# Mamba-style block on one core: the first row's front in another order, and the taps of the convolutions issued from ScalarE's queue

## The chip, the cores and the metric

The kernel runs on one core of a Trainium2 chip. The metric is the device time of one execution in microseconds, the median of the runs shown. Five engines work beside each other, each with its own instruction stream, and meet only at semaphores: TensorE (PE in the rows, its weight loads PEld), VectorE (DVE), ScalarE (ACT), GpSimd (POOL) and SyncE (SP), which only issues DMAs.

## What is computed

```python
def branch(x_in, z, conv_w, conv_b, xp_w, dt_w, dt_b, A_log, Dp):
    xc = silu(causal_depthwise_conv4(x_in, conv_w) + conv_b)
    dt, Bm, Cm = split(xc @ xp_w.T, [64, 80])
    dt = softplus(dt @ dt_w.T + dt_b)
    # h = exp(dt*A)*h + (dt*x)*B ;  y = sum_n h*C + D*x      over 512 steps, 16 states
    return ssm_scan(xc, dt, -exp(A_log), Bm, Cm, Dp) * silu(z)

x_in, z = split(layernorm(u) @ in_proj_w.T)            # u: 8 rows of 512 x 256, inner width 512
y = branch_fwd(x_in, z) + reverse(branch_bwd(reverse(x_in), reverse(z)))
x = u + layernorm(y @ out_proj_w.T)
x = x + layernorm((silu(layernorm(x) @ wg.T) * (layernorm(x) @ wu.T)) @ wd.T)
```

All of it is float32. wg, wu and wd are integers times 1/127.

## The kernel before, in words

The eight batch rows are worked off one after the other. A row has 2 directions x 16 states = 32 steps of 4 channel tiles (J = 4), so 128 **slots** (SLOTS, line 36). In each pair of slots ScalarE makes two decays (L590), GpSimd two drives (L530, dt*x times the row of B that a DMA spreads over all partitions, b_wide, L428), VectorE one scan over both tiles (L869); TensorE transposes the states (L714), and VectorE adds them up weighted with C (L893), one tile in four going over ScalarE (L604) and GpSimd (L549). ScalarE's decays live in a ring of four PSUM banks, so it can be at most two pairs ahead of the scan.

All other work is cut into **pieces** that are put between the slots by a planner, `place`: in_proj, conv_fwd and conv_bwd, x_proj, dt, z, c_t and d_term of the next row (NEXT), the output projections and the feed-forward part of the row before (TAIL). `place` gives every piece of TensorE a slot; `LAGS` says how many slots later an engine takes up its own part of the piece. Two PSUM banks in turn take what TensorE writes for pieces, and a fill has to wait until the fill before the last was read. The pieces of row 0 ahead of its first slot stand in the list `START` and are worked off one by one, with no scan beside them. `FIRST_ONLY` holds what else row 0 has to do inside its own slots, in the place of the list `LATER_ORDER` for later rows.

The convolution runs on TensorE. For this x_in (the first half of in_proj, 512 channels in four tiles j) goes from ScalarE's copy (L654) over SyncE's store (L467) to a DRAM tensor `x_rows` with three zeros of padding at both ends, and comes back as `x_taps`, four copies shifted by one step each (L453, four DMAs of 257.5 KB per tile: the piece `x_load`). conv_fwd and conv_bwd of tile j both read x_taps of tile j (L772), and ScalarE's Silu (L661) makes xc of it. x_in and x_taps have two buffers each: copy j waits for the store of j-2, and x_load j for conv_bwd j-2. x_proj 0 (forward) needs all four conv_fwd, x_proj 1 all four conv_bwd. SyncE stores the rows of B that x_proj gives (L479, b_rows) and loads them again as b_wide (L428).

SyncE issues, in this order: x, the weights (L431 to L447), the pads (L493, four DMAs of 6 KB with runs of 12 bytes) after `consts_made`, then what `walk` gives: first all pieces of START in order, then the slots. So the first `load_b` stands behind SyncE's part of the last piece of START, x_proj 1. ScalarE likewise: the decays of slot 0 come behind its part of that piece.

ScalarE has one function table at a time: Silu, softplus and exp need different ones, and each change is an ACT_TABLE_LOAD (L576, L661, L691).

Of the kernel before, what the change touches and what calls it, by code (L numbers as in the profile page):

```python
# [53 lines left out]
def several(name, whose, args, first=0):  # L54
    return [(name, k, whose, first) for k in args]
# [4 lines left out]
    [("norm_in", 0, HERE, 0)] + several("x_t", HERE, range(K_MODEL)) + several("in_proj", HERE, [0, 1]) + several("x_load", HERE, [0, 1])  # L60
    + several("in_proj", HERE, [2, 3]) + [("conv_fwd", 0, HERE, 0), ("conv_bwd", 0, HERE, 0), ("x_load", 2, HERE, 0),
                                          ("conv_fwd", 1, HERE, 0), ("conv_bwd", 1, HERE, 0), ("x_load", 3, HERE, 0),
                                          ("conv_fwd", 2, HERE, 0), ("conv_bwd", 2, HERE, 0), ("conv_fwd", 3, HERE, 0)]
    + [("x_proj", 0, HERE, 0), ("conv_bwd", J - 1, HERE, 0)]
    + [("dt_fwd", 0, HERE, 0), ("c_t", 0, HERE, 0)] + several("dt_fwd", HERE, range(1, J)) + [("x_proj", 1, HERE, 0)])

FIRST_ONLY = (
    [("c_t", 1, HERE, 2)]
# [22 lines left out]
    "sp": {"": (4, {"gate": 0, "z": 0, "down_proj": 6, "in_proj": 2, "x_load": 0})},  # L91
    "act": {"": (2, {"norm_x1": 4, "norm_in": 4, "x_t": 2, "conv_fwd": 2, "z": 2, "in_proj": 2})},
# [187 lines left out]
def build(nc, a, out):  # L280
    ctx = ExitStack()
    with ctx:
# [3 lines left out]
        def sem(name):  # L286
            return ctx.enter_context(nc.semaphore(name))
# [77 lines left out]
        x_taps_loaded = [sem(f"x_taps_loaded{k}") for k in range(2)]  # L365
# [36 lines left out]
        def _(sp):  # L402
# [46 lines left out]
            def load_taps(row, j):  # L449

                sp.wait_ge(x_rows_stored[j], row.count(16, 16))
                for k in range(D_CONV):
                    sp.dma_start(x_taps[k * CH:(k + 1) * CH, j % 2, :, :],  # L453
                                 x_rows[row.parity, j, :, k:k + L + PAD].rearrange("(g c) t -> c g t", c=CH)).then_inc(x_taps_loaded[j % 2], 16)

# [8 lines left out]
            def piece(row, name, arg, part):  # L464
                if name == "in_proj":
                    emptied(sp, row, ("in_proj", arg))
                    sp.dma_start(x_rows[row.parity, arg, :, PAD:PAD + L], x_in[:, arg % 2, :]).then_inc(x_rows_stored[arg], 16)  # L467
                if name == "x_load":
                    if row.first() and arg == 0:
                        sp.wait_ge(pads_stored, 16 * 4)  # L470
                    if arg >= 2:

                        sp.wait_ge(bank_filled, Fill(row, "conv_bwd", arg - 2).filled())
                    load_taps(row, arg)
                if name == "x_proj":
                    emptied(sp, row, ("x_proj", arg))


                    sp.dma_start(b_rows[row.parity, arg], proj[DT_RANK:DT_RANK + N_STATE, arg, :]).then_inc(b_stored[arg], 16)  # L479
                if name == "gate":  # L480
                    load_x1(row)
                if name == "z" and arg == 0 and not row.last():
                    load_x(row + 1)
                if name == "down_proj":
                    number = row.index()
                    emptied(sp, row, ("down_proj", arg))
                    sp.dma_start(out[bass.ds(number, 1), arg * 2 * P:(arg + 1) * 2 * P, :].rearrange("b (t p) d -> p (b t) d", p=P),
                                 x1[:, 2 * arg:2 * arg + 2, :]).then_inc(out_stored, 16)

            sp.wait_ge(consts_made, 1)  # L490
            for parity in range(2):
                for first in (0, PAD + L):
                    sp.dma_start(x_rows[parity, :, :, first:first + PAD].rearrange("j p c -> p j c"), zeros[:, :, :]).then_inc(pads_stored, 16)  # L493

# [5 lines left out]
        def _(pool):  # L500
# [5 lines left out]
            pool.memset(zeros[:, :, :], 0.0).then_inc(consts_made, 1)  # L506

# [59 lines left out]
        def _(act):  # L567
# [67 lines left out]

            def piece(row, name, arg, part):
                if name in ("norm_in", "norm_x1"):
# [12 lines left out]
                elif name == "in_proj":  # L650
                    if arg >= 2:
                        act.wait_ge(x_rows_stored[arg - 2], row.count(16, 16))
                    f, done = read_bank(row, name, arg)
                    act.activation(x_in[:, arg % 2, :], BANK(f), ACT.Copy).then_inc(done, 1)  # L654
# [46 lines left out]
        def _(pe):  # L701
# [32 lines left out]
            def piece(row, name, arg, chunk):  # L734
# [32 lines left out]
                elif name in ("conv_fwd", "conv_bwd"):  # L767

                    r = int(name == "conv_bwd")
                    pe.wait_ge(x_taps_loaded[arg % 2], row.count(16 * D_CONV * J // 2, 16 * D_CONV * (arg // 2 + 1)))  # L770
                    for g in range(GROUPS):
                        last = pe.matmul(banks[g * CH:(g + 1) * CH, f.bank, :], conv_taps[:, r, arg, g, :], x_taps[:, arg % 2, g, r * PAD:r * PAD + L],  # L772
                                         start=True, stop=True)
# [242 lines left out]
```

## Time and profile before

| | us |
|---|---|
| median of 3 runs | 1985.63 (1982.07 to 1987.02) |
| the profiled execution | 1986.45 |
| its span, first to last instruction | 1984.7 |
| DVE busy | 1788.8 (90%) |
| POOL busy | 1589.2 (80%) |
| PE busy | 1426.5 (72%) |
| ACT busy | 1397.8 (70%) |
| VectorE's scans, L869, x512 | 1168.3 busy, 85.4 idle before them |
| VectorE's sums, L893, x765 | 538.7 busy, 3.2 idle before them |
| DMA queues | 24.1% of 16 engines' span |

Busy time is time with an instruction on the engine; a wait is put down to what came last. In a row of the timeline stand the start, the duration, the engine and line, the operation with its output and inputs, how many like it follow each other (xN), and in brackets the idle time before it and who ended it. SPq marks the issue of a DMA, which is not its transfer.

### The profile page before, as it was taken

What the parts mean: (1) busy time and instruction counts of PE and PEld (TensorE: products, weight loads), DVE (VectorE), ACT (ScalarE), POOL (GpSimd) and SP (SyncE); (2) the same over time, 40 slices, a digit from 0 to 9 for tenths busy, and PEclk for the clock granted to TensorE, in tenths of its full rate; (3) what the DMA queues carried; (4) which work ended last, traced back from release to release, by engine and by line L of the source; (5) the groups of instructions that cost most, each with busy time, mean ns of one, the idle gap of its engine ahead of it and who ended that gap; (6) DMA issues with size and microseconds to landing.
All of it is one profiled execution on the core that took longest, in us unless ns stands there. A gap on an engine that the chain in (4) does not pass through costs nothing. (4 is left out here: it accounts for less than half of the span.)

```text
span 1984.7 us, 23836 instructions
## 1 busy us (share of the span) xinstructions
PE 1426.5 (72%) x6976; PEld 912.0 (46%) x6976; DVE 1788.8 (90%) x1792; ACT 1397.8 (70%) x2109; POOL 1589.2 (80%) x840
## 2 busy tenths in 40 slices
PE   4667667777768777777677777777777777776667
PEld 1343455454544545444454435445454444544554
DVE  4399999999999989899999999999999998999972
ACT  2578757858788596876968677785968769695432
POOL 0588998888988888788988889788898879888840
PEclk8778759998899988898989988999989999898658
DMA  8106111025111432116111151114311162111100
GB/s 213 50 27 152 42 54 48 33 74 120 49 45 38 104 82 64 38 33 153 51 49 38 53 135 54 43 37 98 89 56 42 37 146 59 38 35 45 44 17 11
DMA packets 81585, 128.65 MB, mean 65 GB/s; under 512 B 13490, under 2 KB 27058, under 8 KB 81460
## 3 DMA queue, kind: packets, MB, share of 16 engines
q1 hardware_dynamic: 81460, 127.14, 24.1%
q8 instruction: 59, 0.97, 0.2%
q14 instruction: 66, 0.54, 0.1%
HBM read 113.98 MB, written 13.13 MB: 64 GB/s over the span
## 5 line engine op out<-in xcount | busy, mean ns | idle before, releaser
L530 POOL TENSOR_TENSOR drive<-dtx,b_wide 128x1024 f32<-128x1024 f32 x512 | 1207.8, 2362 | 249.1 <-DVE h L869 196.1
L869 DVE TENSOR_TENSOR_SCAN h<-decay,drive 128x1024 f32<-128x1024 f32 x512 | 1168.3, 2282 | 85.4 <-issue 77.1
L714 PE MATMUL h_t<-ident,h 128*128 128x128 f32 x4096 | 672.3, 307 | 505.0 <-DVE acc L893 460.1
L714 PEld LDWEIGHTS h_t<-ident,h 128*128 128x128 f32 x4096 | 511.9, 157 | 825.1 <-DVE h L869 697.4
L590 ACT ACTIVATE decay<-dt,a_neg 128x511 f32<-128x511 f32 x1024 | 659.8, 680 | 173.4 <-DVE h L869 169.2
L893 DVE SCALAR_TENSOR_TENSOR acc<-h_t,c_nat,acc 128x512 f32<-128x512 f32 x765 | 538.7, 732 | 3.2 <-PE h_t L714 2.9
L549 POOL TENSOR_TENSOR acc<-acc,h_scaled 128x512 f32<-128x512 f32 x255 | 324.5, 1272 | 14.1 <-ACT h_scaled L604 11.3
L604 ACT ACTIVATE h_scaled<-h_t,c_nat 128x512 f32<-128x512 f32 x256 | 173.2, 677 | 123.4 <-PE h_t L714 114.1
L576 ACT ACT_TABLE_LOAD x188 | 241.2, 1283 | 3.3
L754 PE MATMUL banks<-normed_t,w_in 128*128 128x512 f32 x256 | 148.9, 706 | 1.3 <-ACT normed_t L649 0.8
L561 POOL TENSOR_TENSOR dtx<-dt,xc 128x512 f32<-128x512 f32 x64 | 81.5, 1275 | 66.5 <-ACT dt L684 66.5
L754 PE MATMUL banks<-normed_t,w_gate 128*128 128x512 f32 x192 | 97.9, 632 | 0.8 <-ACT normed_t L649 0.8
L754 PE MATMUL banks<-w_down,hidden 128*128 128x256 f32 x384 | 94.1, 385 | 0.9 <-DVE hidden L975 0.9
L772 PE MATMUL banks<-x_taps,conv_taps 128*32 128x512 f32 x512 | 81.4, 764 | 17.6 <-DMA x_taps<-x_rows 17.6
L754 PE MATMUL banks<-normed_t,w_up 128*128 128x512 f32 x192 | 92.9, 603 | 0.4
L754 PE MATMUL banks<-skip_diag,xc 128*128 128x128 f32 x512 | 77.1, 304 | 1.2 <-ACT c_nat L671 1.2
L754 PEld LDWEIGHTS banks<-skip_diag,xc 128*128 128x128 f32 x512 | 73.1, 220 | 6.5 <-issue 6.5
L754 PEld LDWEIGHTS banks<-normed_t,w_in 128*128 128x128 f32 x256 | 53.4, 230 | 44.7 <-issue 39.7
L754 PEld LDWEIGHTS banks<-w_down,hidden 128*128 128x128 f32 x384 | 69.6, 193 | 9.0 <-issue 1.7
L754 PE MATMUL banks<-proj,w_dt 97*128 97x512 f32 x128 | 69.1, 624 | 3.7 <-ACT z L691 2.0
L754 PE MATMUL banks<-w_out,hidden 128*128 128x256 f32 x256 | 64.5, 400 | 0.9 <-DVE hidden L947 0.9
L754 PE MATMUL banks<-xc,w_xproj 128*96 128x512 f32 x128 | 63.2, 612 | 0.8 <-ACT xc L661 0.8
(79 smaller groups left out, 793.0 us busy)
## 6 DMA issues: line engine op xcount, KB each, us to landing
b_wide<-b_rows SPq DMA_DIRECT2D x256, 256.0 KB, 3.2
x_taps<-x_rows SPq DMA_DIRECT2D x128, 257.5 KB, 5.6
x<-in_u SPq DMA_DIRECT2D x16, 512.0 KB, 5.0
x_rows<-x SPq DMA_DIRECT2D x32, 256.0 KB, 3.0
out<-x SPq DMA_DIRECT2D x16, 256.0 KB, 3.6
w_in<-in_in_proj_w SPq DMA_DIRECT2D x1, 1024.0 KB, 6.4
acc<-in_w_gate SPq DMA_DIRECT2D x1, 768.0 KB, 5.3
acc<-in_w_up SPq DMA_DIRECT2D x1, 768.0 KB, 6.8
```

The costliest lines, as they stand in the source:

```text
L530: pool.tensor_tensor(drive[:, at:at + 2, :], dtx[:, r, j:j + 2, :], b_wide[:, step % B_RING, :].unsqueeze(1).broadcast_to([P, 2, L]), ALU. ...
L549: pool.tensor_tensor(summed, summed, h_scaled[:, (STEPS * row.index() + step) % SCALED, :], ALU.add).then_inc(pool_acc_made, 1)
L561: pool.tensor_tensor(dtx[:, r, arg, :], dt[:, r, arg, :], xc[:, r, arg, :], ALU.mult).then_inc(dtx_made, 1)
L576: act.preload_act_table_set(TABLES[which])
L590: act.activation(decay[:, slot % RING, lo:lo + L - 1], dt[:, r, j, lo:lo + L - 1], ACT.Exp, scale=a_neg[:, r, j, n:n + 1]).then_inc(decay_ ...
L604: act.activation(h_scaled[:, (STEPS * row.index() + step) % SCALED, :], h_t[:, ON_POOL % 2, :], ACT.Copy, scale=c_nat[:, row.parity, r, ON ...
L714: last = pe.transpose(h_t[:, number % 2, j * P:(j + 1) * P], h[:, step % 2, j, t * P:(t + 1) * P], ident[:, :])
L754: last = pe.matmul(into, *pairs[k], start=(k == 0), stop=(k == len(pairs) - 1))
L772: last = pe.matmul(banks[g * CH:(g + 1) * CH, f.bank, :], conv_taps[:, r, arg, g, :], x_taps[:, arg % 2, g, r * PAD:r * PAD + L], start=Tr ...
L869: dve.tensor_tensor_scan(pair(h[:, step % 2], j), pair(decay, bank), pair(drive, slot % DRIVES), 0.0, ALU.mult, ALU.add).then_inc(scan_mad ...
L893: dve.scalar_tensor_tensor(out=summed, in0=h_t[:, number % 2, :], scalar=c, in1=summed, op0=ALU.mult, op1=ALU.add).then_inc(acc_made, 1)
```

## The change

Three things change, and what is computed stays the same.

- The four pad DMAs are issued by GpSimd instead of SyncE.
- Row 0: the order of START. All in_proj and x_load come first, then all conv_fwd, x_proj 0, all conv_bwd, dt_fwd. Copies 2 and 3 of in_proj go to `drive`, taps 2 and 3 to parts of `dtx` and `h`, so that in row 0 they wait for no earlier buffer. x_proj 1 leaves START and goes to FIRST_ONLY, ahead of c_t 1 and the dt_bwd.
- All rows: `load_taps`, four DMAs per tile, is issued by ScalarE instead of SyncE, with its waits. In the rows after the first it has the place that `x_load` has with lag 0 on ScalarE's list. There are four semaphores `x_taps_loaded` instead of two.

```diff
 START = (
-    [("norm_in", 0, HERE, 0)] + several("x_t", HERE, range(K_MODEL)) + several("in_proj", HERE, [0, 1]) + several("x_load", HERE, [0, 1])
-    + several("in_proj", HERE, [2, 3]) + [("conv_fwd", 0, HERE, 0), ("conv_bwd", 0, HERE, 0), ("x_load", 2, HERE, 0),
-                                          ("conv_fwd", 1, HERE, 0), ("conv_bwd", 1, HERE, 0), ("x_load", 3, HERE, 0),
-                                          ("conv_fwd", 2, HERE, 0), ("conv_bwd", 2, HERE, 0), ("conv_fwd", 3, HERE, 0)]
-    + [("x_proj", 0, HERE, 0), ("conv_bwd", J - 1, HERE, 0)]
-    + [("dt_fwd", 0, HERE, 0), ("c_t", 0, HERE, 0)] + several("dt_fwd", HERE, range(1, J)) + [("x_proj", 1, HERE, 0)])
+    [("norm_in", 0, HERE, 0)] + several("x_t", HERE, range(K_MODEL)) + several("in_proj", HERE, range(J)) + several("x_load", HERE, range(J))
+    + several("conv_fwd", HERE, range(J)) + [("x_proj", 0, HERE, 0)] + several("conv_bwd", HERE, range(J))
+    + [("dt_fwd", 0, HERE, 0), ("dt_fwd", 1, HERE, 0), ("c_t", 0, HERE, 0)] + several("dt_fwd", HERE, range(2, J)))
...
 FIRST_ONLY = (
-    [("c_t", 1, HERE, 2)]
+    [("x_proj", 1, HERE, 2), ("c_t", 1, HERE, 0)]
...
-    "sp": {"": (4, {"gate": 0, "z": 0, "down_proj": 6, "in_proj": 2, "x_load": 0})},
-    "act": {"": (2, {"norm_x1": 4, "norm_in": 4, "x_t": 2, "conv_fwd": 2, "z": 2, "in_proj": 2})},
+    "sp": {"": (4, {"gate": 0, "z": 0, "down_proj": 6, "in_proj": 2})},
+    "act": {"": (2, {"norm_x1": 4, "norm_in": 4, "x_t": 2, "conv_fwd": 2, "z": 2, "in_proj": 2, "x_load": 0})},
...
+        x_taps_first = {2: dtx[:, :, :, :].rearrange("p a j t -> p (a j t)")[:, 0:GROUPS * (L + PAD)],
+                        3: h[:, :, :, :].rearrange("p a j t -> p (a j t)")[:, H * D_MODEL:H * D_MODEL + GROUPS * (L + PAD)]}
+
+        def x_staged(row, j):
+            return drive[:, j, :] if row.first() and j >= 2 else x_in[:, j % 2, :]
+
+        def taps_of(row, j):
+            return x_taps_first[j].rearrange("p (g t) -> p g t", g=GROUPS) if row.first() and j >= 2 else x_taps[:, j % 2, :, :]
...
-            sp.wait_ge(consts_made, 1)
-            for parity in range(2):
-                for first in (0, PAD + L):
-                    sp.dma_start(x_rows[parity, :, :, first:first + PAD].rearrange("j p c -> p j c"), zeros[:, :, :]).then_inc(pads_stored, 16)
...
+            pool.wait_ge(consts_made, 1)
+            for parity in range(2):
+                for first in (0, PAD + L):
+                    pool.dma_start(x_rows[parity, :, :, first:first + PAD].rearrange("j p c -> p j c"), zeros[:, :, :]).then_inc(pads_stored, 16)
...
+            def load_taps(row, j):
+
+                if row.first() and j == 0:
+                    act.wait_ge(pads_stored, 16 * 4)
+                if j >= 2 and not row.first():
+
+                    act.wait_ge(bank_filled, Fill(row, "conv_bwd", j - 2).filled())
+                act.wait_ge(x_rows_stored[j], row.count(16, 16))
+                for k in range(D_CONV):
+                    act.dma_start(taps_of(row, j)[k * CH:(k + 1) * CH],
+                                  x_rows[row.parity, j, :, k:k + L + PAD].rearrange("(g c) t -> c g t", c=CH)).then_inc(x_taps_loaded[j], 16)
+
             def piece(row, name, arg, part):
+                if name == "x_load":
+                    load_taps(row, arg)
+                    return
...
-                    if arg >= 2:
+                    if arg >= 2 and not row.first():
                         act.wait_ge(x_rows_stored[arg - 2], row.count(16, 16))
```

## Rows read from the trace of the kernel before

**Rows 1.** The page, part 1: busy time, share of span, instructions.

```profile
PE 1426.5 (72%) x6976; PEld 912.0 (46%) x6976; DVE 1788.8 (90%) x1792; ACT 1397.8 (70%) x2109; POOL 1589.2 (80%) x840
```

**Rows 2.** Waits, 130 to 1850 us: us in total, times, longest.

```profile
DVE h L869 <- issue: 70.3, 64, 2.3
```

**Rows 3.** Timeline of SyncE's queue, 0 to 90 us: start, us, what.

```profile
13.81 6.59 SPq L493 DMA_DIRECT2D x_rows<-x  x4
20.44 1.48 SPq L467 DMA_DIRECT2D x_rows<-x  x2
25.85 3.87 SPq L453 DMA_DIRECT2D x_taps<-x_rows  x8
...
38.60 4.19 SPq L453 DMA_DIRECT2D x_taps<-x_rows  x8
60.15 10.40 SPq L479 DMA_DIRECT2D b_rows<-proj  x2
70.60 8.40 SPq L428 DMA_DIRECT2D b_wide<-b_rows  x4
```

**Rows 4.** DMA issues, 0 to 90 us: count, KB each, us to landing.

```profile
h<-in_w_down SPq DMA_DIRECT2D x1, 768.0 KB, 8.6
```

**Rows 5.** Timeline of all engines, 0 to 80 us.

```profile
1.44 0.11 POOL L506 MEMSET x<- 128x12 f32 x1
...
16.85 0.60 ACT L654 ACTIVATE x<-banks 128x512 f32<-128x512 f32 x1 [3.93 <-PE banks L754]
...
25.79 1.33 ACT L654 ACTIVATE x<-banks 128x512 f32<-128x512 f32 x2 [6.36 <-DMA x_rows<-x]
...
32.80 3.64 PE L772 MATMUL banks<-x_taps,conv_taps 128*32 128x512 f32 x16 [10.57 <-DMA x_taps<-x_rows]
...
45.89 3.64 PE L772 MATMUL banks<-x_taps,conv_taps 128*32 128x512 f32 x16 [4.88 <-DMA x_taps<-x_rows]
...
50.79 1.94 PE L772 MATMUL banks<-x_taps,conv_taps 128*32 128x512 f32 x8 [1.26 <-DMA x_taps<-x_rows]
...
53.52 5.97 PE L754 MATMUL banks<-xc,w_xproj 128*96 128x512 f32 x8 [0.80 <-ACT xc L661]
...
59.43 1.06 PE L772 MATMUL banks<-x_taps,conv_taps 128*32 128x512 f32 x8
59.53 0.59 ACT L666 ACTIVATE proj<-banks 96x512 f32<-96x512 f32 x1 [6.06 <-PE banks L754]
...
62.56 0.60 ACT L684 ACTIVATE dt<-banks 128x512 f32<-128x512 f32 x1
...
65.05 3.71 POOL L561 TENSOR_TENSOR dtx<-dt,xc 128x512 f32<-128x512 f32 x3 [0.54 <-ACT dt L684]
...
74.01 13.85 POOL L530 TENSOR_TENSOR drive<-dtx,b_wide 128x1024 f32<-128x1024 f32 x6 [5.26 <-issue]
...
76.48 2.29 DVE L869 TENSOR_TENSOR_SCAN h<-decay,drive 128x1024 f32<-128x1024 f32 x1 [3.45 <-POOL drive L530]
```

**Rows 6.** Timeline, 80 to 110 us, ScalarE and VectorE.

```profile
84.08 0.22 ACT L671 ACTIVATE c_nat<-banks 128x64 f32<-128x64 f32 x1 [3.97 <-DVE acc L888]
...
88.91 2.29 DVE L869 TENSOR_TENSOR_SCAN h<-decay,drive 128x1024 f32<-128x1024 f32 x1 [4.86 <-issue]
...
103.62 2.29 DVE L869 TENSOR_TENSOR_SCAN h<-decay,drive 128x1024 f32<-128x1024 f32 x1 [0.97 <-issue]
```

**Rows 7.** Timeline, convolution stretches of rows 3 and 4: SyncE, ScalarE, VectorE.

```profile
928.06 1.74 SPq L453 DMA_DIRECT2D x_taps<-x_rows  x4
...
930.33 1.28 ACT L576 ACT_TABLE_LOAD   x1
...
933.02 2.29 DVE L869 TENSOR_TENSOR_SCAN h<-decay,drive 128x1024 f32<-128x1024 f32 x1 [1.75 <-issue]
...
1160.52 2.73 SPq L453 DMA_DIRECT2D x_taps<-x_rows  x4
...
1162.82 1.28 ACT L576 ACT_TABLE_LOAD   x1
```

More of the change, by code:

```diff
@@ L364, in build @@
         x_rows_stored = [sem(f"x_rows_stored{j}") for j in range(J)]
-        x_taps_loaded = [sem(f"x_taps_loaded{k}") for k in range(2)]
+        x_taps_loaded = [sem(f"x_taps_loaded{j}") for j in range(J)]
         b_stored = [sem(f"b_stored{r}") for r in range(2)]
@@ L447, in _ @@
             sp.dma_start(down_i32.rearrange("p (i n) -> p i n", i=H), a["w_down"].rearrange("(i p) n -> p i n", p=P)).then_inc(w_int_loaded, 16)
[L449 to L454, printed above, removed]
             def unit(row, slot):
@@ L466, in piece @@
                     emptied(sp, row, ("in_proj", arg))
[L467 to L470, printed above, removed]
-                    if arg >= 2:
-                        sp.wait_ge(bank_filled, Fill(row, "conv_bwd", arg - 2).filled())
-                    load_taps(row, arg)
+                    sp.dma_start(x_rows[row.parity, arg, :, PAD:PAD + L], x_staged(row, arg)).then_inc(x_rows_stored[arg], 16)
                 if name == "x_proj":
@@ L650, in piece @@
                 elif name == "in_proj":
-                    if arg >= 2:
+                    if arg >= 2 and not row.first():
                         act.wait_ge(x_rows_stored[arg - 2], row.count(16, 16))
                     f, done = read_bank(row, name, arg)
-                    act.activation(x_in[:, arg % 2, :], BANK(f), ACT.Copy).then_inc(done, 1)
+                    act.activation(x_staged(row, arg), BANK(f), ACT.Copy).then_inc(done, 1)
                 elif name in ("conv_fwd", "conv_bwd"):
@@ L769, in piece @@
                     r = int(name == "conv_bwd")
-                    pe.wait_ge(x_taps_loaded[arg % 2], row.count(16 * D_CONV * J // 2, 16 * D_CONV * (arg // 2 + 1)))
+                    pe.wait_ge(x_taps_loaded[arg], row.count(16 * D_CONV, 16 * D_CONV))
                     for g in range(GROUPS):
-                        last = pe.matmul(banks[g * CH:(g + 1) * CH, f.bank, :], conv_taps[:, r, arg, g, :], x_taps[:, arg % 2, g, r * PAD:r * PAD + L],
+                        last = pe.matmul(banks[g * CH:(g + 1) * CH, f.bank, :], conv_taps[:, r, arg, g, :], taps_of(row, arg)[:, g, r * PAD:r * PAD + L],
                                          start=True, stop=True)
```

## The prediction

> **What bounds the kernel now.** I read the page first. VectorE is busy for 1788.8 of 1984.7 us, 90% of the span [rows 1]: its scans and accumulations are the work, and what is not VectorE's work is a place where it waits. So I looked for VectorE's idle time. Between 130 and 1850 us, about seven eighths of the run, the view of waits gives its scans only 70.3 us of idleness in 64 pieces [rows 2]. The big piece is at the start: the first scan begins at 76.48 us [rows 5], and between the scans of the first row one gap of 4.86 us follows [rows 6]. Everything ahead of the first scan is a serial front of row 0 that nothing covers, and a microsecond saved in it is a microsecond of the span.
>
> Then I followed the front through SyncE's queue and the other engines. SyncE issues the four stores of the pads from 13.81 to 20.40, and only then the store of x_in 0 [rows 3], though ScalarE had written it at 17.45 [rows 5]. ScalarE's copies 2 and 3 wait until 25.79 for that store to land [rows 5], the tap loads 0 and 1 are issued at 25.85, and loads 2 and 3 only from 38.60 [rows 3], behind conv_bwd 0 and 1. TensorE's convolutions start at 32.80, 45.89 (j=2) and 50.79 (conv_fwd 3), each as its taps land; x_proj 0 starts at 53.52 and its copy ends at 60.12 [rows 5]. Last, SyncE stands at the store of B for the backward direction until 70.55 and issues the first b_wide load at 70.60 [rows 3]; GpSimd multiplies from 74.01, the scan follows at 76.48 [rows 5].
>
> **The change in the front.** *Pads on GpSimd's queue.* Removed from SyncE: 6.59 us of issue ahead of the store of x_in 0. The store can go at 17.5. It still stands in the same queue behind w_down, issued just ahead of the pads, which takes 8.6 us to land [rows 4], that is until about 21.8. I add 1.2 us for 256 KB at the pace of the taps (below) and take 23.0. Bounds: 21.8, if it lands with w_down, and 25.8, if it lands as late as now. The gain here is 25.85 - 23.0 = 2.85 us. What GpSimd takes for its four issues no row shows. GpSimd has nothing to do until dt 0 is there after 62.56 [rows 5], so below the cost is nothing; above, the pads as GpSimd issues them may land later than 23.0, and then each microsecond is lost one for one. I take nothing, since the zeros are ready at 1.55 [rows 5], 12 us before SyncE's issues.
>
> *All taps in one stream.* With in_proj 2 and 3 staged in drive and the taps 2 and 3 in buffers of their own, the four loads go back to back. The first took 25.85 to 32.80, 6.95 us; the next in a stream took 50.79 - 45.89 = 4.9 us [rows 3, 5]. In a row: 23.0 + 6.95 + 3 x 4.9 = 44.65, and 0.8 for the x_in stores that now share the DMA engines: 45.4 for the start of conv_fwd 3, against 50.79. Bounds: 43 and 48. ScalarE issues the 16 loads at about 0.48 us each (3.87 for eight [rows 3]), 7.7 us; that is hidden, because the transfers take 4.9 per four and the issues 1.9.
>
> *From conv_fwd 3 to dt.* The stretch up to the end of x_proj 0's copy is unchanged, 60.12 - 50.79 = 9.33 us: 54.7. The matmuls of x_proj end 0.6 before, at 54.1. Now four conv_bwd follow instead of one. One took 1.06 us at the full clock [rows 5]; four are 4.4 with their hand-overs, to 58.5. Silu, the table load (1.28) and hand-overs make about 2.1, so dt 0 starts at 60.6, where it started at 62.56. GpSimd's four dtx follow 0.65 later at 3.71 / 3 = 1.24 each, to 66.2. The first drive and its hand-over took 76.48 - 74.01 = 2.47 [rows 5]: first scan at 68.7. Bound above: conv_bwd at the low clock, 1.94 each as conv_fwd 3 [rows 5], adds 3.5 us.
>
> *x_proj 1 behind the first scan.* b_wide no longer stands behind it. B is stored at 54.8; the b_wide load takes 74.01 - 70.60 = 3.4, and with as much for the far smaller store it is there by 61.6, over four microseconds before GpSimd can use it. So dtx is late next, not b_wide. Front: 76.48 - 68.7 = **7.8 us gained** (4 to 11: 2.4 more if conv_fwd 3 starts at 43, 0.8 more without hand-overs). x_proj 1's matmuls and copy now lie under the scans of row 0, where TensorE has room (72% busy over the whole run); I cost them at nothing, 3.6 us if the cover is gone.
>
> *The gap at 84 us.* Now ScalarE does c_t 1 and dt_bwd 0 in slot 5, waits there for VectorE's first accumulation (84.08), and loads two tables ahead of decay 6; VectorE idles 4.86 us before the scan at 88.91. By the planner's rules on the new list these two go to slot 9, when that accumulation is long done. A dt piece later in row 0 costs 0.97 us (the scan at 103.62) [rows 6]. I take 0.5 left and **4.4 us gained** (3.9 to 4.9).
>
> **The change in the seven later rows.** The planner's orders for TensorE, VectorE and GpSimd stay as they are; the 16 tap loads of each row go to ScalarE. Loads 0 and 1 fall in slots 79 and 81, where ScalarE waits for VectorE anyhow and its decays are a pair of slots ahead of their scan: nothing. Loads 2 and 3 fall behind the Silus of conv 0 and 1. There ScalarE sets the pace: Silu pair, table load, four decays and so on without a gap, and the scan waits 1.75 us [rows 7]. What matters is whether the issue lies beside queued work. Now SyncE issues load 2 when conv_bwd 0 is filled, 928.06 to 929.80, while ScalarE is still in its Silus; its next table load begins at 930.33. In four of seven rows the issue would end in time like this; in three, as 1160.52 + 2.73 = 1163.25 against 1162.82 [rows 7], it would be 0.4 late. Load 3 has more room. If ScalarE's queue reads on while its engine works, the cost is 3 x 0.4 = 1.3 us. Bounds: nothing, and 14 x 1.74 = 24.4 us if each issue stands in line with the ACTIVATEs.
> That engine instructions are queued and the DMA is worked off beside them is what the Trainium skill says (Perfetto Trace Analysis, "Per-instruction lifecycle"): the sequencer pushes an ACTIVATE into a wait queue and reads on, while a hardware-issued DMA occupies the sequencer itself. By that rule the cost is the 1.3 us; the trace of before has no DMA issued by ScalarE that could show it.
>
> SyncE's queue loses those waits. GpSimd waits somewhat less for b_wide; its idle time is not what VectorE waits for, so nothing is gained.
>
> **Sum.** 1986.45 (the profiled execution: span 1984.7 and 1.75 around it) - 7.8 - 4.4 + 1.3 = 1975.5. The median shown, 1985.63, is 0.8 below that execution; I predict **1974.8 us**.
>
> **Rivals.**
> 1. *The issue is ScalarE's own time (slower).* Place: the stretch with the convolutions, slots 91 and 95 of each row but the first's front. Each of the 14 loads pushes the next decays by 1.74 us, and the scans with them: 1974.8 - 1.3 + 24.4 = 1997.9. It decides from 12.2 / 14 = 0.87 us of delay per load on. For it: ScalarE has no gap there [rows 7]. Against: the copies 2 and 3 of x_in took 1.33 us for two [rows 5], so the second starts within 0.13 us of the first's end although it has waits of its own: something reads ahead of the engine. Between the two, a delay of 0.5 us per load gives 1980.5.
> 2. *The pads are late, or in the way.* If GpSimd's issue makes them land 5 us later than 23.0, or they slow the loads of x and w_in that the front begins with, 7.8 shrinks to about 3: 1980. For it: pads of 12 bytes held SyncE 1.65 us each [rows 3]. Against: they have from 1.55 to 23 us.
> The Trainium skill (SBUF — State Buffer, "SBUF: two separate sides") states that descriptors of a DMA issued by GpSimd are written by GpSimd's own cores and that VectorE's two-port modes lock them out meanwhile. By it the pads would be late only while VectorE runs such operations; that would cost this rival's 5 us at most, and no row here shows a GpSimd issue.
> 3. *The stream of four is no faster than two pairs.* If the DMA engines share stores and loads badly and conv_fwd 3 starts at 48, 2.6 us are lost: 1977.4, inside the forecast.
>
> **How the numbers follow.** Forecast as summed, from the upper bounds of both gains and no late issue (1985.6 - 11 - 4.9 = 1969.7) to 4 us in the front and the rest as taken (1978.6) or a little more: 0.69, up to 1979.5. Rival 2, or a small delay per load, 1979.5 to 1985: 0.15. Delay near the break-even, 1985 to 1991: 0.04. Rival 1: 0.12. The range takes in the first two, 1969.5 to 1985. About 0.3%, 6 us, is what a measurement of this kernel can tell from no change: faster than 1979.7 is 0.70, within 1979.7 to 1991.6 is 0.18, slower is 0.12.
>
> **What would show it.** First scan at 68 to 70 us; conv_fwd 3 near 45.4; b_wide landed before dtx is done; no gap over 1 us between the scans of slots 4 and 6. On the row of ScalarE the exp table load still follows the conv 0 Silus at once, with the four issues beside the Silus; scans in the convolution stretch still wait 1.75 us. If the wait is 3 us or more there, rival 1 holds. Wrong altogether would be a first scan later than 74 us.

## The result and the profile after

The changed kernel takes 1975.6 us (median of five, 1970.2 to 1976.7) against 1985.63 before: a ratio of 0.995, with a 95% interval of 0.9931 to 0.9969. The profiled execution took 1975.78 us, its span is 1974.0 (before 1986.45 and 1984.7).

The page after, part 1, and the waits of VectorE's scans between 120 and 1840 us:

```profile
PE 1423.8 (72%) x6976; PEld 913.6 (46%) x6976; DVE 1788.2 (91%) x1792; ACT 1397.2 (71%) x2109; POOL 1593.0 (81%) x844
```
```profile
DVE h L875 <- issue: 71.6, 67, 3.0
```

The work is the same to 0.6 us on VectorE. Its waits for "issue" behind the front are nearly those of [rows 2] too: 71.6 us here; in the kernel before it is 71.3 over this same window, and 70.3 over 130 to 1850. So the gain lies ahead of them. The front, from the timeline of all engines between 0 and 104 us (start, duration, engine and line, what, idle time before it and who ended it):

```profile
1.86 3.15 POOL L497 DMA_DIRECT2D x_rows<-x  x4 [0.30 <-POOL x L493]
...
12.88 0.23 DVE L826 TENSOR_SCALAR a_neg<-a_neg 128x128 f32<-128x128 f32 x1 [6.29 <-DMA a_neg<-in_bwd_A_log]
...
13.14 0.31 ACT L653 ACTIVATE a_neg<-a_neg 128x128 f32<-128x128 f32 x1 [2.76 <-DVE a_neg L826]
...
14.57 9.92 PE L760 MATMUL banks<-normed_t,w_in 128*128 128x512 f32 x16 [2.10 <-ACT normed_t L655]
...
18.98 3.08 SPq L466 DMA_DIRECT2D x_rows<-x  x2
...
24.53 0.60 ACT L660 ACTIVATE drive<-banks 128x512 f32<-128x512 f32 x1 [1.12 <-PE banks L760]
...
24.60 3.94 ACTq L636 DMA_DIRECT2D x_taps<-x_rows  x8
...
32.67 1.94 PE L778 MATMUL banks<-x_taps,conv_taps 128*32 128x512 f32 x8 [8.17 <-DMA x_taps<-x_rows]
...
46.70 1.93 PE L778 MATMUL banks<-h,conv_taps 128*32 128x512 f32 x8 [2.65 <-DMA h<-x_rows]
...
55.59 0.59 ACT L672 ACTIVATE proj<-banks 96x512 f32<-96x512 f32 x1 [6.21 <-PE banks L760]
...
57.79 18.74 SPq L434 DMA_DIRECT2D b_wide<-b_rows  x5
...
61.36 1.08 ACT L690 ACTIVATE dt<-banks 128x512 f32<-128x512 f32 x2
...
62.04 4.93 POOL L552 TENSOR_TENSOR dtx<-dt,xc 128x512 f32<-128x512 f32 x4 [57.02 <-ACT dt L690]
...
66.94 16.19 POOL L521 TENSOR_TENSOR drive<-dtx,b_wide 128x1024 f32<-128x1024 f32 x7
...
69.40 2.29 DVE L875 TENSOR_TENSOR_SCAN h<-decay,drive 128x1024 f32<-128x1024 f32 x1 [1.47 <-POOL drive L521]
...
85.56 2.29 DVE L875 TENSOR_TENSOR_SCAN h<-decay,drive 128x1024 f32<-128x1024 f32 x1 [1.73 <-issue]
```

Four things have changed. GpSimd's drive follows its dtx with no gap (62.04 + 4.93 = 66.97), where it waited 5.26 us in [rows 5]. The four convolutions stand in one stream, some 4.7 us apart. The first scan is 7.08 us earlier than in [rows 5]. And where a scan waited 4.86 us in [rows 6], the longest wait of this stretch is 1.73 us.

The convolution stretch of row 1, timeline of 450 to 470 us, answers to [rows 7]:

```profile
453.58 1.28 ACT L667 ACT_TABLE_LOAD   x1
...
454.01 1.28 ACTq L636 DMA_DIRECT2D x_taps<-x_rows  x3
...
454.88 0.69 ACT L667 ACTIVATE xc<-banks,b_conv 128x512 f32<-128x512 f32 x1
...
455.32 0.45 ACTq L636 DMA_DIRECT2D x_taps<-x_rows  x1
...
456.16 1.28 ACT L567 ACT_TABLE_LOAD   x1
...
458.84 2.29 DVE L875 TENSOR_TENSOR_SCAN h<-decay,drive 128x1024 f32<-128x1024 f32 x1 [1.76 <-issue]
```

ScalarE's queue issues four DMAs from 454.01 to 455.77, while its engine loads a table and runs two Silus (the second starts at 455.46) with no idle time; the exp table follows at once. The scan waits 1.76 us, as it waited 1.75 before. Here the issue is hidden. It is not hidden everywhere: earlier in the same row, between 430 and 440 us, load 0 outlasts what ScalarE has queued, and its next decay waits for the end of the issue (431.75 + 1.92 = 433.67):

```profile
431.75 1.92 ACTq L636 DMA_DIRECT2D x_taps<-x_rows  x2
...
433.72 1.30 ACT L581 ACTIVATE decay<-dt,a_neg 128x511 f32<-128x511 f32 x2 [1.65 <-issue]
```

No scan is late for it (those at 432.73, 436.23 and 439.07 start without idle time), since the decays there are ahead of their scan, as the prediction had it.

**How far one execution can be read.** VectorE sets decays to zero at the start of each direction (two memsets), and those mark the half rows. From the timeline of VectorE I took the second memset of row 0 (start of the work in slots), the second memset of row 1 (end of row 0), and the span's end. Each ratio is against executions of the kernel before taken beside that run, with medians of 1984.2 to 1985.9, so it needn't be the quotient of two medians of this table.

| profiled execution | row 0 starts | row 0 | rows 1 to 7 and end | median, us | ratio to before, 95% |
|---|---|---|---|---|---|
| before | 78.78 | 220.9 | 1685.1 | 1985.63 | |
| after | 71.70 | 220.1 | 1682.2 | 1975.6 | 0.995, 0.9931 to 0.9969 |
| xproj1_only | 74.97 | 219.2 | 1685.2 | 1979.92 | 0.9965, 0.9953 to 0.9977 |
| xproj1_in_front | 77.09 | 221.9 | 1681.2 | 1982.29 | 0.9988, 0.9979 to 0.9996 |
| act_only | 78.78 | 221.8 | 1680.0 | 1985.78 | 1.0001, 0.9991 to 1.0011 |
| loads_on_sp | 72.17 | 219.2 | 1682.6 | 1977.06 | 0.9958, 0.9945 to 0.9971 |
| half_loads | 72.14 | 223.7 | 1705.8 | 2003.44 | 1.0088, 1.0073 to 1.0102 |
| pads_on_sp | 73.56 | 218.7 | 1679.6 | 1975.61 | 0.9948, 0.9934 to 0.9962 |
| a_exp_late | 72.52 | 220.3 | 1682.3 | 1976.7 | 0.995, 0.9938 to 0.9962 |
| dt_first | 72.80 | 220.7 | 1682.4 | 1973.42 | 0.9943, 0.9931 to 0.9954 |
| weights_late | 73.79 | 218.5 | 1682.6 | 1976.69 | 0.9961, 0.9947 to 0.9975 |
| weights_exp_late | 70.78 | 220.9 | 1682.4 | 1976.73 | 0.9965, 0.9951 to 0.9979 |
| all_late | 67.74 | 220.7 | 1682.2 | 1972.52 | 0.9935, 0.9922 to 0.9949 |
| load0_ahead | 67.49 | 220.1 | 1682.0 | 1973.01 | 0.9944, 0.9928 to 0.996 |

Without half_loads the later rows take 1679.6 to 1685.2 with nothing in the edits that orders them, act_only beside before among them. So the 2.8 us by which rows 1 to 7 were shorter after are not a gain of the change. The start of row 0 is, and a trace shows it more finely than the times, which hold only differences of some 3 us apart.

The front has scatter of its own, though. before, xproj1_only and act_only do the same work up to tap load 0, and issued it at 25.85, 27.70 and 27.12. Six kernels with the pads on GpSimd and the weights ahead of the stores issued it between 24.60 and 25.52. With one trace of each kernel, a difference of less than a microsecond in the front says nothing by itself; only the row that names the wait does.

### The profile page after: what moved, and what is told of

Its sections match the earlier page's. It is cut to its first block and busy times, and to the rows that moved or that the text cites. A ratio compares the mean times of both kernels' runs of the same rounds, so it can differ in the third digit from the quotient of the medians.

```text
span 1974.0 us, 23833 instructions
## 1 busy us (share of the span) xinstructions
PE 1423.8 (72%) x6976; PEld 913.6 (46%) x6976; DVE 1788.2 (91%) x1792; ACT 1397.2 (71%) x2109; POOL 1593.0 (81%) x844
## 5 line engine op out<-in xcount | busy, mean ns | idle before, releaser
L760 PE MATMUL banks<-normed_t,w_in 128*128 128x512 f32 x256 | 143.9, 685 | 2.4 <-ACT normed_t L655 2.1
L778 PE MATMUL banks<-x_taps,conv_taps 128*32 128x512 f32 x480 | 72.4, 728 | 11.0 <-DMA x_taps<-x_rows 11.0
L760 PE MATMUL banks<-proj,w_dt 97*128 97x512 f32 x128 | 70.3, 635 | 2.7 <-ACT z L697 2.3
## 6 DMA issues: line engine op xcount, KB each, us to landing
dtx<-x_rows ACTq DMA_DIRECT2D x4, 257.5 KB, 10.7
```

What stands on the lines that cost most here:

```text
L760: last = pe.matmul(into, *pairs[k], start=(k == 0), stop=(k == len(pairs) - 1))
```

## The experiments

**Which part brought the gain.** First x_proj 1 alone, in the kernel before:

```diff
-    + [("dt_fwd", 0, HERE, 0), ("c_t", 0, HERE, 0)] + several("dt_fwd", HERE, range(1, J)) + [("x_proj", 1, HERE, 0)])
+    + [("dt_fwd", 0, HERE, 0), ("c_t", 0, HERE, 0)] + several("dt_fwd", HERE, range(1, J)))
 FIRST_ONLY = (
-    [("c_t", 1, HERE, 2)]
+    [("x_proj", 1, HERE, 2), ("c_t", 1, HERE, 0)]
```

> The kernel before with one edit: x_proj 1 leaves START and goes to FIRST_ONLY ahead of c_t 1. Theory 1 (most of the gain is this move: b_wide no longer stands behind x_proj 1): dt 3 is done at 66.8 and dtx at 68.8 as before, b_wide is there by then, so the first scan comes at 68.8 + 2.5 = 71.3 instead of 76.5, and the gap of 4.86 us in slots 4 to 6 shrinks to about 1.7 as in the changed kernel: together 8.3 us, about 1977. Theory 2 (the stream of taps and the pads carry the gain, as my sum had it, in which this move was worth nothing of its own in the front): first scan at 75 or later, and only the gap is gained, about 1982.

Timeline of 0 to 95 us:

```profile
27.70 3.93 SPq L453 DMA_DIRECT2D x_taps<-x_rows  x8
...
63.22 16.59 SPq L428 DMA_DIRECT2D b_wide<-b_rows  x5
...
72.68 2.29 DVE L869 TENSOR_TENSOR_SCAN h<-decay,drive 128x1024 f32<-128x1024 f32 x1 [1.59 <-POOL drive L530]
...
89.42 2.29 DVE L869 TENSOR_TENSOR_SCAN h<-decay,drive 128x1024 f32<-128x1024 f32 x1 [1.38 <-issue]
```

b_wide goes 7.38 us earlier than in [rows 3], the first scan is 3.8 us earlier although the tap loads happened to start 1.85 later than in [rows 3], and the gap shrinks from 4.86 to 1.38. The time falls by 5.7 us by the medians, between the two theories (1977 and 1982); the trace speaks for the first. Then the counter-test, the changed kernel with x_proj 1 back at the end of START:

```diff
+ several("dt_fwd", HERE, range(2, J)) + [("x_proj", 1, HERE, 0)])
 FIRST_ONLY = (
-    [("x_proj", 1, HERE, 2), ("c_t", 1, HERE, 0)]
+    [("c_t", 1, HERE, 2)]
```

> The changed kernel with x_proj 1 back at the end of START and c_t 1 first in FIRST_ONLY. Theory 1: SyncE's first b_wide load stands behind it again; x_proj 1's matmuls run from 64.3, its copy ends at 68.6, the store and the load follow, GpSimd begins near 73 and the first scan comes near 75.3 instead of 69.4; the gap of 4.9 us is back: about 9 us of the 10 are lost, 1984 to 1985. Theory 2: the first scan stays within 2 us of 69.4 and the loss is that of the gap, 3 us, about 1979.

```profile
46.05 1.93 PE L778 MATMUL banks<-h,conv_taps 128*32 128x512 f32 x8 [2.34 <-DMA h<-x_rows]
...
68.52 8.78 SPq L434 DMA_DIRECT2D b_wide<-b_rows  x4
...
74.79 2.29 DVE L875 TENSOR_TENSOR_SCAN h<-decay,drive 128x1024 f32<-128x1024 f32 x1 [3.85 <-POOL drive L521]
...
87.22 2.29 DVE L875 TENSOR_TENSOR_SCAN h<-decay,drive 128x1024 f32<-128x1024 f32 x1 [4.86 <-issue]
```

conv_fwd 3 is as early as in the changed kernel, and still b_wide is issued at 68.52 and the gap is whole again. 6.7 of the 10 us go, where I had expected 9. All the rest of the change together (order and buffers of the front, pads, loads on ScalarE) keeps 1.7 us in the trace (76.48 to 74.79) and 3.3 in the time. So the move of x_proj 1 is about two thirds of the change.

**Does a DMA from ScalarE cost its time?** The kernel before, its SyncE part of x_load handed to ScalarE, nothing else:

```diff
-    "sp": {"": (4, {"gate": 0, "z": 0, "down_proj": 6, "in_proj": 2, "x_load": 0})},
+    "sp": {"": (4, {"gate": 0, "z": 0, "down_proj": 6, "in_proj": 2})},
...
-                    sp.dma_start(x_taps[k * CH:(k + 1) * CH, j % 2, :, :],
+                    act.dma_start(x_taps[k * CH:(k + 1) * CH, j % 2, :, :],
```

> The kernel before with one edit: the tap loads of all rows are issued by ScalarE instead of SyncE; START, pads and buffers are as before. Theory 1 (the issue lies beside queued ScalarE work): the seven later rows take what they took, the front changes by under 1 us, total within 2 us of before. Theory 2 (rival 1: the issue stands in line with the ACTIVATEs): up to 24 us slower, with waits of 3 us or more before the scans of the convolution stretch, where before they are 1.75.

The ratio is 1.0001 (0.9991 to 1.0011), the scans' waits between 130 and 1850 us are the same to the tenth in sum:

```profile
DVE h L870 <- issue: 70.3, 68, 2.5
```

Rival 1 has fallen. In the front the order of ScalarE's list does show: its copies of x_in 2 and 3 started at 30.94, behind the eight issues of loads 0 and 1 (27.12 to 30.84), and yet the first scan is at 76.49, as before: b_wide (70.53 there, 70.60 before) sets it in both. The other way round, the changed kernel with its loads on SyncE (the same lines, reversed):

> The changed kernel with one part undone: the tap loads of all rows are issued by SyncE again, in row 0 too (behind the four stores of x_in). Theory 1 (the issue is free on ScalarE, so moving it there gains nothing either): in row 0 SyncE comes to load 0 only after store 3 at about 25.5, so the first scan comes 1 us later; the later rows are the same; total within 2 us of the changed kernel. Theory 2 (four issues in ScalarE's stretch of convolutions cost something after all): the later rows become shorter by several us in sum.

The first tap load went at 25.52 and the first scan at 69.87, 0.5 us later than after, which is within the scatter of the front; the ratio (0.9958) can't be told from 0.995. So it isn't shown that the place of the loads gains anything, and if it does, it is about half a microsecond.

Then the issue doubled, eight DMAs of half the size per tile, in all rows:

```diff
-                    act.dma_start(taps_of(row, j)[k * CH:(k + 1) * CH],
-                                  x_rows[row.parity, j, :, k:k + L + PAD].rearrange("(g c) t -> c g t", c=CH)).then_inc(x_taps_loaded[j], 16)
+                    for g in range(0, GROUPS, 2):
+                        act.dma_start(taps_of(row, j)[k * CH:(k + 1) * CH, g:g + 2],
+                                      x_rows[row.parity, j, g * CH:(g + 2) * CH, k:k + L + PAD].rearrange("(g c) t -> c g t", c=CH)
+                                      ).then_inc(x_taps_loaded[j], 16)
```

> The changed kernel with each tap load cut in two (8 DMAs per tile of 129 KB instead of 4 of 257.5 KB, all rows), so that ScalarE's queue issues for about 3.5 us per tile instead of 1.8. Theory 1 (the issue is hidden only as long as the queued work of ScalarE lasts, some 2.3 us from conv_bwd's fill to the exp table load): load 2 of each of seven rows is about 1.2 us late, load 3 less: 8 to 12 us slower than the changed kernel, as a longer wait before the first scan behind each Silu pair (3 instead of 1.75 us). Theory 2 (issue and engine are quite independent): within 2 us of the changed kernel. Theory 3 (in line with the engine): 24 us slower.

It takes 27.8 us more than the changed kernel. Timeline of 430 to 470 us:

```profile
435.49 0.67 ACT L595 ACTIVATE h_scaled<-h_t,c_nat 128x512 f32<-128x512 f32 x1
...
435.71 4.46 ACTq L637 DMA_DIRECT2D x_taps<-x_rows  x6
...
440.22 0.69 ACT L581 ACTIVATE decay<-dt,a_neg 128x511 f32<-128x511 f32 x1 [4.05 <-issue]
...
462.43 2.36 ACTq L637 DMA_DIRECT2D x_taps<-x_rows  x5
...
464.82 1.28 ACT L567 ACT_TABLE_LOAD   x1 [2.08 <-issue]
```

And the waits of VectorE between 120 and 1868 us:

```profile
DVE h L877 <- issue: 97.7, 80, 4.5
```

Two things are in these rows. ScalarE's queue reads on and issues beside an ACTIVATE that was queued ahead (435.71 beside 435.49). And as soon as the queued work has run out, the next ACTIVATE waits for the end of the issues (the decay starts at 440.22, the six end at 440.17). The scans wait 26.1 us more than after: nearly the whole loss. I had expected 8 to 12 us from loads 2 and 3 alone. Loads 0 and 1 cost as well: the eight issues of load 0 last from 434.87 to 440.17, and the scans at 441.60 and 446.61 wait 1.21 and 2.07 us.

**What sets tap load 0?** The pads back on SyncE, ahead of the x_in stores (`pool.` replaced by `sp.` in the four pad DMAs):

> The changed kernel with the four pad DMAs back on SyncE's queue behind the weights. Theory 1 (pads on GpSimd's queue delay the small weight loads that the scaling of a_neg waits for: first in_proj matmul at 14.6 instead of 13.1 in the kernel before): in_proj begins at 13.1 again, but the store of x_in 0 waits for the pads, tap load 0 is issued near 25.9 instead of 24.6, so 1.3 us are lost in the end. Theory 2 (the 2.85 us of my sum): tap load 0 comes 2.85 us later than with the pads on GpSimd, at 27.4, and the first scan with it. A third outcome, no loss at all, would say that the pads' place is worth nothing either way.

in_proj starts at 13.48 instead of 14.57, tap load 0 goes at 27.16, near theory 2's 27.4, and the first scan starts at 71.27, 1.87 later than after. That is as much as the front scatters, but the other runs say the same: the four kernels with the pads on SyncE issued tap load 0 between 25.85 and 27.70, the six with the pads on GpSimd and the weights ahead of the stores between 24.60 and 25.52. In the time nothing of it is to be seen (0.9948). Next, the Exp of a_neg, which held ScalarE's first copy (12.88 and 13.14 above), goes from the piece x_t 0 to behind the copy of x_in 0 in the piece in_proj 0:

```diff
-                    if name == "x_t" and arg == 0 and row.first():
-
-                        act.wait_ge(a_min, 1)
-                        act.activation(a_neg[:, :, :, :], a_neg[:, :, :, :], ACT.Exp).then_inc(a_exp, 1)
...
                     act.activation(x_staged(row, arg), BANK(f), ACT.Copy).then_inc(done, 1)
+                    if arg == 0 and row.first():
+
+                        act.wait_ge(a_min, 1)
+                        act.activation(a_neg[:, :, :, :], a_neg[:, :, :, :], ACT.Exp).then_inc(a_exp, 1)
```

> The changed kernel with ScalarE's Exp of a_neg moved from ahead of x_t's first copy to behind in_proj 0's copy in row 0. In the changed kernel that Exp waits for small weight loads that land at 12.9 instead of 10.5 since the pads go beside them, and in_proj begins at 14.57 instead of 13.06. Theory 1 (the store of x_in 0 is held by the weights ahead of it in SyncE's queue, not by its issue): in_proj begins at 13.1, the store is issued 1.5 us earlier, but tap load 0 gains at most 0.7 us and so does the first scan (68.7 to 69.4). Theory 2 (the late Exp is on the front's path): the first scan comes 1.5 us earlier, 67.9.

The store of x_in 0 goes 1.53 us earlier, at 17.45, and the load no earlier, at 24.99; first scan 70.22. So I took the weights ahead of the store for the cause, as the prediction had, and moved the three (w_up and w_down as w_gate):

```diff
-            sp.dma_start(gate_i32.rearrange("p (k n) -> p k n", k=K_MODEL), a["w_gate"].rearrange("(k p) n -> p k n", p=P)).then_inc(w_int_loaded, 16)
...
                     sp.dma_start(x_rows[row.parity, arg, :, PAD:PAD + L], x_staged(row, arg)).then_inc(x_rows_stored[arg], 16)
+                    if row.first() and arg == J - 1:
+                        sp.wait_ge(x_taps_loaded[J - 1], 16 * D_CONV)
+                        sp.dma_start(gate_i32.rearrange("p (k n) -> p k n", k=K_MODEL), a["w_gate"].rearrange("(k p) n -> p k n", p=P)).then_inc(w_int_loaded, 16)
...
```

> The kernel after, but SyncE issues the three loads of the integer weights (w_gate, w_up, w_down, 768 KB each) only when the last taps of row 0 have landed, instead of ahead of the stores of x_in. Theory 1 (the store of x_in 0, issued at 18.98, lands late because these weights still run in its queue until about 22.9): the store lands about 2 us after its issue, tap load 0 goes at about 21 instead of 24.60, conv_fwd 3 starts near 43 instead of 46.70, and the first scan near 66 instead of 69.40. VectorE casts the integer weights in some 9 us from about 52 on, ahead of its first scan. The kernel takes about 3.4 us less than the kernel after: 1972. Theory 2 (the time from the store's issue to the tap load is that of the store and of its semaphore, whatever is queued ahead): tap load 0 stays at 24 to 25, the first scan at 69 or later, and the time at 1975 to 1977.

> As the kernel with the integer weights loaded behind the last taps, and the Exp of a_neg stands behind the copy of x_in 0 on ScalarE. That move alone brought nothing (tap load 0 at 24.99, first scan 70.22) although the store of x_in 0 was issued 1.5 us earlier. Theory 1 (it brought nothing because the weights ahead in the queue held the store): now it does bring its 1.5 us, with the store issued at 17.45, tap load 0 at about 19.5 and the first scan at 64 to 65; the time is about 1971. Theory 2 (the load waits for something else, such as the pads or the landing of a transfer's semaphore): tap load 0 no earlier than in the kernel with the late weights alone.

weights_late, 12 to 100 us:

```profile
25.12 0.60 ACT L662 ACTIVATE drive<-banks 128x512 f32<-128x512 f32 x1 [1.12 <-PE banks L762]
...
25.19 4.13 ACTq L638 DMA_DIRECT2D x_taps<-x_rows  x8
```

weights_exp_late:

```profile
22.28 0.60 ACT L658 ACTIVATE drive<-banks 128x512 f32<-128x512 f32 x1 [1.12 <-PE banks L762]
...
22.34 3.88 ACTq L638 DMA_DIRECT2D x_taps<-x_rows  x8
...
53.64 0.96 DVE L845 CAST w_gate<-acc 128x1536 f32<-128x1536 int32 x1 [32.84 <-DMA h<-in_w_down]
```

The late weights alone brought nothing at tap load 0, and the first scan came at 71.49, 2.1 us later than after. Together with the late Exp they brought 2.3 us at tap load 0, not the 4 to 5 expected. Neither theory had the whole cause; the rows have it: the load is issued 0.06 or 0.07 us behind the *start of the copy of x_in 3*, as after (24.53, 24.60). In START all in_proj stand ahead of all x_load, and since ScalarE issues now, its copies 1 to 3 stand ahead of the load. There were two waits of nearly the same end.

The view of the DMAs gives the other one, the time from issue to landing of the store of x_in 0. It is 5.1 us after (18.98 to about 24.1, half a microsecond before copy 3), 7.5 us in a_exp_late (17.45 to 24.95, and the load goes at 24.99, with copy 3 long started at 22.61), and 2.3 us in both kernels with late weights. So the weights do hold the store, and the order of ScalarE's list comes just behind: taking away one wait shows the other.

The gain reached the first scan by less, 68.49 for 69.40. VectorE's preparation of the weights (casts from 53.64, then sums and multiplications to 62.5) now reaches into GpSimd's dtx (from 59.53), and drive starts at 66.03, 7.18 us after dt 0 where the changed kernel took 5.58.

**dt ahead of conv_bwd.** In a_exp_late's kernel, with taps 2 in the feed-forward's buffer:

```diff
-    + several("conv_fwd", HERE, range(J)) + [("x_proj", 0, HERE, 0)] + several("conv_bwd", HERE, range(J))
-    + [("dt_fwd", 0, HERE, 0), ("dt_fwd", 1, HERE, 0), ("c_t", 0, HERE, 0)] + several("dt_fwd", HERE, range(2, J)))
+    + several("conv_fwd", HERE, range(J)) + [("x_proj", 0, HERE, 0)]
+    + [("dt_fwd", 0, HERE, 0), ("dt_fwd", 1, HERE, 0), ("c_t", 0, HERE, 0)] + several("dt_fwd", HERE, range(2, J)) + several("conv_bwd", HERE, range(J)))
```

> As a_exp_late, and in row 0 the four dt_fwd and c_t 0 come ahead of the four conv_bwd (taps 2 lie in hidden, since dtx is written earlier). It costs ScalarE one more table load (1.28) ahead of the decays. Theory 1 (the four conv_bwd on the way from x_proj 0 to dt, 3 us more than before, are the term that limits the front now): dt 0 at about 57.6 instead of 61.4, dtx done near 63, first decays near 67.3 are then late next: first scan at 67.4, about 2 us earlier than in the changed kernel. Theory 2 (b_wide or the taps set the first scan): no more than 0.5 us earlier than a_exp_late. If it holds it is faster than both kernels, 1972 to 1974.

dt 0 comes at 58.84, 3.3 us earlier than there, GpSimd's first drive at 64.55, and the first scan at 70.50, no earlier: it starts right behind the memset at 70.35, which waits for the decays, and ScalarE makes those only after the Silus of conv_bwd. A wait on dtx was replaced by one on decay. I had expected the first decays near 67.3; they came at 68.91. Then with the late weights, and last with x_load 0 ahead of in_proj 3:

> As the last, and dt_fwd and c_t 0 stand ahead of the four conv_bwd in START, with the taps 2 in the buffer of the feed-forward part. Theory 1: as in the kernel with this order alone, dt 0 comes 2.4 us earlier and the decays that follow the Silus of conv_bwd set the first scan, so that it starts where it does without the new order, 64 to 65.5, and the time is about 1971. Theory 2 (the earlier dt and drives are worth something): the first scan 2 us earlier than that, at 62.5, and 1969.

> As the kernel with all three late (integer weights behind the last taps, Exp of a_neg behind the copy of x_in 0, dt ahead of conv_bwd), and x_load 0 stands ahead of in_proj 3 in START, so that ScalarE issues the taps 0 before its copy of x_in 3. In the three kernels with late weights the first tap load was issued 0.06 to 0.07 us after the start of that copy (25.12 and 25.19, 22.28 and 22.34, 22.24 and 22.31). Theory 1 (with the weights gone from the queue, the order of ScalarE's list is the last wait ahead of tap load 0; the store of x_in 0, issued at 17.7, has landed by 20.5): the load is issued at about 20.6, right behind the start of the copy of x_in 2, the stream of taps moves ahead by up to 1.7 us, and the first scan starts at about 64 instead of 65.45; the time is about 1971 instead of 1972.5, which is no more than can just be measured. Theory 2 (the store itself lands only near 22.3): the load stays at 22 or later and holds the copy of x_in 3 back with it, so that the first scan is at 65.5 or later and the time 1972.5 to 1974.

all_late, 0 to 95 us:

```profile
22.31 4.37 ACTq L638 DMA_DIRECT2D x_taps<-x_rows  x8
...
42.56 1.94 PE L780 MATMUL banks<-h,conv_taps 128*32 128x512 f32 x8 [1.93 <-DMA h<-x_rows]
...
54.47 7.47 POOL L554 TENSOR_TENSOR dtx<-dt,xc 128x512 f32<-128x512 f32 x4 [49.45 <-ACT dt L692]
...
65.45 2.29 DVE L877 TENSOR_TENSOR_SCAN h<-decay,drive 128x1024 f32<-128x1024 f32 x1
```

load0_ahead:

```profile
20.10 1.85 ACTq L638 DMA_DIRECT2D x_taps<-x_rows  x4
...
26.07 1.82 ACTq L638 DMA_DIRECT2D hidden<-x_rows  x4
...
42.92 1.93 PE L780 MATMUL banks<-h,conv_taps 128*32 128x512 f32 x8 [2.92 <-DMA h<-x_rows]
...
65.19 2.29 DVE L877 TENSOR_TENSOR_SCAN h<-decay,drive 128x1024 f32<-128x1024 f32 x1
```

all_late's first scan is 3.95 us ahead of the changed kernel's, and its time, 1972.5, 3.1 below; the intervals (0.9922 to 0.9949 and 0.9931 to 0.9969) overlap, so only the trace says that it beats the changed kernel. Against a_exp_late, the weights and the order together brought 4.8 us of front; alone the weights brought 1.7 and the order nothing. In load0_ahead the load went at 20.10, right behind the start of the copy of x_in 2 (20.03); the store had landed by then (17.22 + 2.4 us), so ScalarE's order was the last wait, as expected. But the stream gained nothing: load 2 waited until 26.07 for its store, and conv_fwd 3 came at 42.92. That store, issued at 20.66 beside the first taps, took 5.4 us to land, where in weights_exp_late, issued ahead of all taps, it took 2.6.

## Why the prediction was right, step by step

The forecast of 1974.8 us is 0.8 below the median, the sum of 1975.5 is 0.3 below the profiled execution. The steps were less exact than the sum, and that they met so closely is luck.

- *Tap load 0 at 23.0.* It went at 24.60, inside the bounds. The step "it still stands in the same queue behind w_down" named one of two waits. w_down landed at 13.67 + 9.2 = 22.9 and not at 21.8, and the store about 1.2 us behind it, as I had put it: that is 1.1 of the 1.6 us. The other 0.5 is what I missed, that each DMA of the moved piece keeps its place in ScalarE's list, behind the copy of x_in 3.
- *Pads at nothing.* GpSimd had issued them by 5.01, they landed within 6.3 us of their issue, and the load never waited for them. But the last small load that VectorE needs came later: the operation on a_neg ran at 12.88, the Exp behind it held ScalarE's next copy, and in_proj started at 14.57. In the kernel before both were earlier (timeline of 0 to 30 us):

```profile
10.58 0.23 DVE L820 TENSOR_SCALAR a_neg<-a_neg 128x128 f32<-128x128 f32 x1 [4.18 <-DMA a_neg<-in_bwd_A_log]
...
13.06 9.17 PE L754 MATMUL banks<-normed_t,w_in 128*128 128x512 f32 x16 [0.78 <-ACT normed_t L649]
```

  pads_on_sp has them at 10.85 and 13.48. In all four kernels with the pads on SyncE the operation on a_neg starts between 10.58 and 11.00, in all ten with the pads on GpSimd between 12.84 and 13.67. That is the second half of rival 2, "in the way", at 1.1 to 1.5 us; the move as a whole still gained some 1.9 us of front.
- *The stream.* From the first issue to conv_fwd 3 it took 22.1 us, predicted 22.4. ScalarE's 16 issues took 8.0 us (7.7) and were hidden. Rival 3 fell.
- *From conv_fwd 3 to the scan.* Predicted 9.3 to the end of proj's copy, 5.9 to dt 0 and 8.1 to the scan; measured 9.48, 5.18 and 8.04, in sum 0.6 less.
- *Front 7.8 us.* 7.08: tap load 0 was 1.6 late, and the two steps after it gave 0.9 back.
- *b_wide no longer the limit.* Right: drive starts as dtx ends. B was stored at 56.21 and b_wide issued at 57.79. By the experiments the move of x_proj 1 was the largest part, and the prediction gave it no price of its own; it was hidden in one sum with the stream.
- *Gap to 0.5, 4.4 us.* The gap at slot 6 is gone, and c_t 1 and dt_bwd 0 are where I put them, in slot 9. But there the dt with its two table loads (80.97 to 84.17 on ScalarE) costs the scan 1.73 us, not 0.5. And most of the 3.1 us won doesn't last: the scan at 156.45 is 9.7 us ahead of the same scan before (166.16), 2.6 more than the front gave; the one at 231.57 only 7.86 (before 239.43), and row 0 as a whole shows 0.8. The rows show what takes it back. The convolutions of row 1 now come two scans later, and the last pair of their Silus stands behind the turn to the backward direction, which the first memset marks. After (timelines of ScalarE and VectorE):

```profile
184.46 0.06 DVE L865 MEMSET decay<- 128x2 f32 x1 [1.61 <-ACT decay L581]
...
187.52 1.26 ACT L667 ACTIVATE xc<-banks,b_conv 128x512 f32<-128x512 f32 x2
```

  Before:

```profile
189.93 1.26 ACT L661 ACTIVATE xc<-banks,b_conv 128x512 f32<-128x512 f32 x2
...
193.88 0.06 DVE L859 MEMSET decay<- 128x2 f32 x1 [0.57 <-ACT decay L590]
```

  Behind the turn the scans then wait 0.20, 0.36, 0.37, 0.18 and 0.76 us up to 225.22, where they waited 0.18 and 0.40 before. xproj1_only has the new order too (Silus at 190.72, turn at 187.66), xproj1_in_front the old one (189.25 and 193.20). So the shift comes with the move of x_proj 1, whose cost in the slots the prediction took as nothing. Over the kernels of the table, row 0 took 221.5 in the mean of the three that have the gap of 4.86, and 219.8 in the ten that don't (half_loads aside): 1.7 us. This term was mis-sized by more than a half.
- *Later rows +1.3.* Not to be seen. Over rows 1 to 7 alone the scans wait 65.2 us for "issue" after and 65.7 before, and the spread of the later rows' times, 5.6 us, is larger. The point that mattered held: the cost is near nothing, not 24.4. In loads 2 and 3 the issue is shorter than what is queued ahead of it; in loads 0 and 1 ScalarE does wait (1.65 us at 433.72), but has the slack. half_loads shows how near the limit was.

In the spans, 10.7 us are 7.08 + 0.8 + 2.8 from front, row 0 and the later rows. The first two are the change's; the last is scatter and happens to fill what the gap and the rest of row 0 fell short. By the trace the change is worth some 8 to 9 us, and the interval of the ratio (6 to 14 us) holds that as well as the forecast's 10.8.

The rule from the Trainium skill that the prediction weighed (Perfetto Trace Analysis, "Per-instruction lifecycle") holds in both halves, as the rows at 454 and 435 us show. What it means for ScalarE as an issuer, that the next ACTIVATE after a drained queue waits until the issue ends (4.05 us beside six issues of 4.46), is shown here.

## What to carry to other kernels

A serial front is set by the last of several waits with nearly the same end: list for each step all that it waits for, its own engine's order included, before pricing the removal of one. DMAs may be given to a busy ScalarE as long as their issue is shorter than what is queued ahead of them, or than the slack that the engine has there; price it by the queued work, not by the engine's busy share. A piece that moves into a full list moves everything behind it: look at what the later pieces then fall on. What a change is worth at 0.3% is read from a milestone in the trace just behind it, since the rest of the run scatters by more, and from several kernels that share the edit, since the milestone scatters too.

## What the runs showed of the hardware

- An issue of a tap DMA took ScalarE 0.46 us in the median of the changed kernel, from 0.31 to 1.42 us, and SyncE 0.43 us before, from 0.30 to 1.57. Halves of the same loads took ScalarE no less, 0.45 in the median (0.31 to 1.84), so cutting a load in two doubled its issue. In loads 0 and 1 of half_loads it stretched to 0.67 to 0.74 in the mean of six (4.00 and 4.46). What stretched it wasn't tried.
- Four DMAs of 6 KB in runs of 12 bytes took GpSimd 3.15 us to issue at the start of the run, SyncE 6.59 behind the weights [rows 3] (6.81 in pads_on_sp, 7.40 in xproj1_only, 8.45 in act_only). Engine and place differ at once, so no run says which of them sets the time.
- The store of x_in 0 (256 KB) landed 2.3 to 2.4 us after its issue in the four kernels with late integer weights, and 4.9 to 7.5 us after it in the six that have these weights (three times 768 KB) ahead of it in the queue and the pads on GpSimd.
- dtx slows while VectorE prepares the weights. Four took 7.47 us in all_late, 5.95 in load0_ahead, 6.53 in weights_exp_late; with VectorE idle they took 4.93 after and 5.08 in dt_first, which has all_late's order. One of them took 2.79 us instead of 1.26 in all_late (at 59.15), beside VectorE's last operation on w_down, which took 2.16 instead of 1.76 (at 58.64). The Trainium skill (SBUF — State Buffer, "SBUF: two separate sides") calls the port pair of VectorE and GpSimd an exclusive lock for a whole instruction; the rows agree with it, but no run separates it from other causes.
